# Six places instead of four for raw expert weights in a graph attention and mixture-of-experts kernel

## The diff under test

The number of raw places goes from four to six. The new place 4 lies in the memory of the value rows `uv`, behind the second halves of the rings of split parts, and the new place 5 behind `eo_lo`, over memory that the attention's masks and sums used. The first five units use places 0, 1, 2, 0, 1 as before; from unit 5 on the places are filled in the cycle 3, 4, 2, 0, 1, 5. One wait is added on the queue of SyncE, ahead of the first unit that uses place 5 (unit 10): for the last of the attention's hidden values.

```diff
--- before.py
+++ after.py
@@ -69,11 +69,12 @@
 UN = E * HID // P
 UPE = HID // P
 WUP, WDN = 2 * KT * P, D
-RAW, UPR, DNR = 4, 8, 10
+RAW, UPR, DNR = 6, 8, 10
 HR = 3
 LAG = 2
 AHEAD = 8
-RAW_OF = (0, 1, 2, 0, 1, 3, 2) + tuple((0, 1, 3, 2)[u % 4] for u in range(UN - 7))
+RAW_CYCLE = (3, 4, 2, 0, 1, 5)
+RAW_OF = (0, 1, 2, 0, 1) + tuple(RAW_CYCLE[u % RAW] for u in range(UN - 5))
 RAW_USE = [RAW_OF[:u + 1].count(RAW_OF[u]) for u in range(UN)]
 RAW_BEFORE = [max((v for v in range(u) if RAW_OF[v] == RAW_OF[u]), default=None) for u in range(UN)]
 
@@ -124,7 +125,7 @@
         ws_lo = keep("ws_lo", [P, KT, D], F32R, S)
         S.close()
         W = ctx
-        w_raw = keep("w_raw", [P, RAW // 2, WUP + WDN], F32, W)
+        w_raw = keep("w_raw", [P, 2, WUP + WDN], F32, W)
         up_hi = keep("up_hi", [P, UPR1, WUP], F32R, W)
         up_lo = keep("up_lo", [P, UPR1, WUP], F32R, W)
         dn_hi = keep("dn_hi", [P, DNR1, WDN], F32R, W)
@@ -194,6 +195,7 @@
         up_lo2 = keep("up_lo2", [P, UPR - UPR1, WUP], F32R, S)
         dn_hi2 = keep("dn_hi2", [P, DNR - DNR1, WDN], F32R, S)
         dn_lo2 = keep("dn_lo2", [P, DNR - DNR1, WDN], F32R, S)
+        w_raw4 = keep("w_raw4", [P, WUP + WDN], F32, S)
         S.close()
         uv = keep("uv", [P, NT, H, PARTS * Q2], BF16)
         rank = keep("rank", [P, E], F32)
@@ -222,6 +224,7 @@
         S = ExitStack()
         eo_hi = keep("eo_hi", [PLACES, D], F32R, S)
         eo_lo = keep("eo_lo", [PLACES, D], F32R, S)
+        w_raw5 = keep("w_raw5", [P, WUP + WDN], F32, S)
         S.close()
         mask = keep("mask", [P, RING, BJ, R], F8)
         S = ExitStack()
@@ -408,7 +411,7 @@
 
         def raw_at(u):
 
-            return (w_raw[:, 0], w_raw[:, 1], w_raw2[:], w_raw3[:])[RAW_OF[u]]
+            return (w_raw[:, 0], w_raw[:, 1], w_raw2[:], w_raw3[:], w_raw4[:], w_raw5[:])[RAW_OF[u]]
 
         def places(u):
 
@@ -1005,6 +1008,8 @@
             sp.wait_ge(batch_done, SLOTS)
             sp.wait_ge(av_ready, NG * RT)
             for u in range(5, UN):
+                if u == RAW_OF.index(5):
+                    sp.wait_ge(hid_ok, NG + 1)
                 load_w(u)
 
             ov = out.rearrange("(t p) d -> p t d", p=P)
```

## The program it belongs to

```python
x = x + elu(attention(layernorm(x), adj) @ W_out + b_out)
z = layernorm(x)
scores = z @ Wg.T                                   # 8 experts
top_scores, top_idx = top_k(scores, 2)
gating = scatter(softmax(top_scores), top_idx)
h1, h2 = z @ W1[e].T, z @ W2[e].T                   # 1024 hidden values for each expert
y = sum_e gating[:, e] * ((silu(h1) * h2) @ W3[e].T)
x = x + y
```

## The kernel as it stood

| | before |
|---|---|
| median of 3 runs | 375.13 us |
| span of the profiled execution, slowest core | 373.9 us |
| spans of the 8 cores | 365.7 to 373.9 us |
| TensorE busy | 347.3 us (93%) |
| VectorE busy | 312.8 us (84%) |
| ScalarE busy | 262.1 us (70%) |
| DMA, raw weights: transfers, median from issue to landing | 64, 6.9 us |
| DMA, mean over the span | 163 GB/s |

### Profiler output for the unedited kernel

The page is one execution under the profiler, slowest core; times in us unless marked ns, Lnnn a source line. Parts: engine busy times, 40 slices in busy tenths (PEclk is TensorE's granted clock), DMA queues, the critical chain, the costliest instruction groups (busy, mean ns, idle before and its releaser), DMA issues.

```text
span 373.9 us, 6224 instructions; the slowest of 8 cores (365.7 to 373.9 us)
## 1 busy us (share of the span) xinstructions
PE 347.3 (93%) x2190; PEld 285.6 (76%) x2190; DVE 312.8 (84%) x543; ACT 262.1 (70%) x487; POOL 134.8 (36%) x115
## 2 busy tenths in 40 slices
PE   7899999959999799999788999989999999999993
PEld 7896789958989678884554787878888888787782
DVE  1877389998999998898878798889889898898852
ACT  1544277977889999995286567758786887778740
POOL 1251122799997989999024800000000000000000
PEclk9998999999999989998978999999999999999999
DMA  5967300001001017820760889969999999989801
GB/s 124 325 131 43 44 3 0 2 0 16 22 18 21 14 20 203 213 90 0 215 209 3 253 261 320 334 213 274 306 337 294 323 296 307 319 257 323 307 2 63
DMA packets 18135, 60.80 MB, mean 163 GB/s; under 512 B 4257, under 2 KB 6321, under 8 KB 18098
## 3 DMA queue, kind: packets, MB, share of 16 engines
q1 hardware_dynamic: 15986, 59.81, 52.4%
q0 software_dynamic: 2112, 0.52, 2.5%
HBM read 61.36 MB, written 0.54 MB: 166 GB/s over the span
## 4 chain that ended last, share of the span: by engine, by line
PE 41%; DMA 17%; DVE 17%; POOL 14%; issue 6%; ACT 3%; SPq 1%; POOLq 1%; DVEq 0%
DMA w_raw<-ffn_w 14%; POOL mask L1060 10%; PE bank L1317 7%; PE bank L1319 6%; PE bank L1318 6%; DMA xall<-x 4%; PE bank L1377 3%; DVE up_lo L677 3%; DVE mask L624 2%; DVE uvr L599 2%; POOL uv L1067 2%; ACT up_hi L1139 2%; DVE uvf L576 2%; PE bank L1392 1%; PE bank L1595 1%
## 5 line engine op out<-in xcount | busy, mean ns | idle before, releaser
L1060 POOL TENSOR_SCALAR mask<-s_bc,s_neg 128x256 uint8<-128x256 f32 x64 | 89.0, 1405 | 5.2 <-PE bank L1377 5.2
L677 DVE TENSOR_TENSOR up_lo<-w_raw,up_hi 128x1024 fp32r<-128x1024 f32 x62 | 77.2, 1246 | 15.0 <-ACT up_hi L1139 14.7
L1139 ACT CAST up_hi<-w_raw 128x1024 fp32r<-128x1024 f32 x64 | 67.4, 1053 | 28.5 <-DMA w_raw<-ffn_w 27.0
L1123 ACT ACTIVATE mask<-s_bc,s_big 128x256 fp8e5<-128x256 f32 x170 | 71.3, 497 | 5.3 <-PE bank L1377 5.3
L1377 PE MATMUL bank<-uv,mask 128*128 128x198 bf16 x512 | 56.1, 256 | 7.2 <-DVE mask L624 4.7
L1377 PEld LDWEIGHTS bank<-uv,mask 128*128 128x128 fp8e5 x512 | 46.6, 100 | 19.3 <-issue 6.8
L1317 PE MATMUL bank<-up_hi,Xe_hi 128*128 128x512 f32 x128 | 51.5, 402 | 4.3 <-DVE Xe_lo L792 2.7
L1319 PE MATMUL bank<-up_hi,Xe_lo 128*128 128x512 f32 x128 | 50.3, 393 | 0.0
L1318 PE MATMUL bank<-up_lo,Xe_hi 128*128 128x512 f32 x128 | 50.2, 392 | 0.0
L1140 ACT CAST dn_hi<-w_raw 128x512 fp32r<-128x512 f32 x64 | 39.6, 620 | 0.0
L680 DVE TENSOR_TENSOR dn_lo<-w_raw,dn_hi 128x512 fp32r<-128x512 f32 x56 | 38.3, 684 | 0.0
(11 more groups left out here) (203 smaller groups left out, 678.2 us busy)
## 6 DMA issues: line engine op xcount, KB each, us to landing
w_raw<-ffn_w SPq DMA_DIRECT2D x64, 768.0 KB, 6.9
xall<-x SPq DMA_DIRECT2D x4, 512.0 KB, 8.8
xall<-x SPq DMA_DIRECT2D x2, 1024.0 KB, 16.5
s_bc<-s_rows SPq DMA_DIRECT2D x16, 128.0 KB, 3.9
w_seqT<-W_seqT SPq DMA_DIRECT2D x1, 1024.0 KB, 13.1
w_out<-W_out SPq DMA_DIRECT2D x1, 1024.0 KB
adj<-adjT POOLq DMA_DIRECT2D x4, 128.0 KB, 7.7
acc<-x SPq DMA_DIRECT2D x1, 512.0 KB
```

The costliest lines, as they stand in the source:

```text
L677: nc.vector.tensor_tensor(ul, raw_at(u)[:, 0:WUP], uh.bitcast(F32), ALU.subtract).then_inc(up_lo_ok, 1)
L1060: nc.gpsimd.tensor_scalar(mask[:, n % RING, k, :].bitcast(U8), s1_bc[:, h % S1_RING, :], s2_neg[:, BJ * b + k, h:h + 1], float(ONE8), ALU. ...
L1123: last = nc.scalar.activation(mask[:, n % RING, k, :], s1_bc[:, h % S1_RING, :], ACT.Relu, scale=BIG, bias=s2_big[:, BJ * b + k, h:h + 1], ...
L1139: nc.scalar.copy(uh, raw_at(u)[:, 0:WUP]).then_inc(up_hi_ok, 1)
```

## Timing with the edit

Run time went down by 0.55%.

| | before | after |
|---|---|---|
| median of 20 runs each | 374.51 us | 372.32 us |
| ratio to before, with its 95% interval | | 0.9945 (0.9928 to 0.9963) |
| span of the profiled execution, slowest core | 373.9 us (core 1) | 370.7 us (core 0) |
| TensorE busy | 347.3 us | 348.9 us |
| raw weights: median from issue to landing | 6.9 us | 6.8 us |

The kernel is faster by 0.55%, about 2.1 us. In some executions of either kernel the cores of one die run slower; the medians count them, the ratio doesn't. The pages give the span and, of the chain of work that ended last, the share of each engine; first the kernel before, then the one after. DMA's share of that chain falls from 17% to 2%.

The account below looks back on a forecast made before the run. The prediction took TensorE to bound the experts' stage, with weight transfers binding only in two stretches worth 3.46 us. Winning about 2.4 of that gave 375.13 - 2.4 = 372.7 us, range 370.6 to 375.5.

Parts of the forecast that it names:

- TensorE bounds the stage, and only its gaps can be won: Experts' stage: TensorE's idle time, 1.83 us (213 to 245) and 1.63 us (305 to 360), 3.46 in all, is the most winnable.
- A gain of 2.4 us of the 3.46: Experts' stage: about 2.4 us of TensorE's 3.46 us of idle time comes back, giving 372.7 us.
- ScalarE's long waits lie mostly in slack: Experts' stage: ScalarE's 24.1 us of raw-weight waits nearly vanish, VectorE's 14.5 us shrink, but most of that lies in slack.
- Two units' head start, not a higher rate, is what the depth brings: Raw-weight queue: DMA engines run at 0.92 or more until 305 us, so depth brings only two units' head start.
- With four a landing of 9.26 us is longer than three units of TensorE's pace, with six it is covered: Raw transfers in the chain, 8.13 and 9.26 us: four places don't cover a 9.26 us landing, six do.
- The way to the other side: Ahead of the output projection: unit 6's early transfer stretches unit 3's from 5.42 to 8.13 us, adding 2.7 us, giving 377.8 us.

## Looking back

### Why the prediction was right, and where it wasn't

**The main cause.** The kernel got faster by 0.55% (374.51 to 372.32 us) because TensorE no longer waits for raw weights that were sent for too late. With four places, the experts' stage took 166.9 to 171.2 us on the eight cores; with more places it takes 166.1 to 166.5 on all of them. Two runs show that it is the time from release to landing. With four places and half of each transfer left out, the transfers land in 3.5 instead of 6.9 us, and the stage has the same 166.1 to 166.5 us. With a single extra place and whole transfers it has them too. Beside a kernel before of 373.38 us these two took 372.31 and 372.34 us.

**TensorE bounds the stage, and only its gaps can be won.** Right. The forecast took TensorE's idle time of 1.83 us (213 to 245) and 1.63 us (305 to 360) as the most that could come back, 3.46 us, and expected 2.4 of it. The medians differ by 2.2 us. As a bound, though, the 3.46 us were too low: between fixed marks in TensorE's program the slowest cores differ by 1.74 us around the first stretch (216 to 257) and by 2.28 from 317 to the end, 4.0 us. Of idle time, the kernel before had only 1.33 and 1.63 us from 216 to 257 and from 317 to 360, the kernel after none in the same parts of its program. So about 1 us of the loss was recorded as busy time. The Trainium skill (Perfetto Trace Analysis, "Identifying the Most-Contended Engine") says that the busy share of the matmuls is no good measure of how near TensorE is to its peak, because they are pipelined; the trace agrees, with 2.96 us of idle time against 4.0 us won.

**A gain of 2.4 us of the 3.46.** Close to the measured 2.2, but partly by luck. The share had no term behind it; the slowest core's stage shrank by 4.1 us, and the time followed by half of that for a reason that the forecast didn't have (below). The gain also differed between comparisons: in one, five places took 1.0 us off 373.38 us; in another, five took 1.8 and six 1.7 us off 375.41.

**ScalarE's long waits lie mostly in slack, in time that TensorE doesn't miss.** Right. On the slowest core its 24.1 us of waits for raw weights went to zero, and the stage shrank by 4.1 us, a sixth of that.

**"Two units' head start, not a higher rate, is what the depth brings."** The reason for this step failed, and its conclusion holds for about half of the gain. It rested on DMA shares of 0.92 and more, which looked as if the engines couldn't catch up later. With the extra depth given from unit 20 on only, thus without any head start, the engines moved 318 GB/s from 245 to 305 us (291 in the kernel before, and TensorE's pace takes 313), ScalarE waited for no transfer behind 260 us, and the late loss was gone while the early one stayed. With the extra depth up to unit 19 only, the early loss was gone, and 18.5 us of late waits were back on the slowest core. So in the traces each part of the stage needs the depth at the place where its own refills go out. In time the two parts aren't equal. Averaged over the eight cores, and as a median over the runs of one comparison, a core's span was 368.95 us before, 369.01 with depth from unit 20 on, 368.36 with depth up to unit 19 and 367.61 with five places throughout, each uncertain by about 0.2. The head start alone brought 0.6 of 1.3 us, the late depth alone nothing; it paid only on top of the head start, and why stays open. The Trainium skill (HBM Reference, "Specifications (TRN2)") gives about 358 GB/s as the share of a core when both cores of a pair read. The 318 GB/s over 60 us lie under it, as would be expected; single slices of 0.85 us reached 426, above it. An estimate from that page: a unit of 768 KB (786,432 bytes) takes 2.2 us at 358 GB/s, less than TensorE's 2.51, so there is room to catch up.

**"With four a landing of 9.26 us is longer than three units of TensorE's pace, with six it is covered."** Right in direction, but it oversized the need: five places cover it as well (373.57 us with five, 373.67 with six, side by side). The chain of the kernel before would have told (start us, us, what):

```profile
213.45 5.63 DMA w_raw<-ffn_w
219.10 1.06 ACT up_hi L1139
220.18 1.04 DVE up_lo L677
221.33 0.69 DVE dn_lo L680
222.09 8.13 DMA w_raw<-ffn_w
```

From the landing of the first transfer (213.45 and 5.63, so 219.08) to the next transfer into the same place (222.09) it is 3.0 us: a cast and two subtractions, beside which the second cast runs. With the median landing of 6.9 us a place is taken for 9.9 us, and four units at TensorE's pace of 2.51 us are 10.0 us: just enough, with nothing left for a longer landing. With the landing of 9.26 us it is taken for 12.3 us, which four don't cover and five, 12.5 us, do.

**The way to the other side: unit 6's earlier transfer slows unit 3's, which gates the output projection.** It didn't come. Unit 6 did go out before unit 3 had landed, at 177.2 to 181.1 us on the eight cores instead of 181.8 to 185.5. Yet unit 3's transfer took 4.1 to 7.3 us on the cores before and 4.2 to 6.2 us after.

**Why 4 us in the slowest cores made only 2.2 us of the time.** The time is that of the core for which start plus stage is longest. The start of the experts varies from core to core by more than the stage did, 198.7 to 206.4 us before and 198.5 to 204.4 after. Before, the core with the latest start (206.4) had a stage of 166.9 us and little to win. On average over the cores the stage fell by 2.3 us (168.5 to 166.3), close to the 2.2 us of the medians; with one profiled execution of each kernel, so close an agreement may be chance.

### What to carry to other kernels

The number of landing places is the time that a place is taken over the consumer's pace, rounded up, and it is the long landings that count, not the median one: here 12.3 over 2.51 asked for five, and the sixth brought nothing. Follow the chain from landing to release instead of adding up the casts and subtractions, since some of them overlap. Count only the gaps of the bounding engine as the gain, and measure them between fixed marks in its program rather than as idle time. A high DMA share doesn't say that a queue can't catch up: compare its best stretch in GB/s with what the consumer takes. And where the slowest of eight cores makes the time, average the spans of all cores over the runs to see a gain that the time alone hides.

### What the runs showed of the hardware that was not expected

One core's raw transfers can run far faster than the stage's average for a few microseconds. The DMA view of the kernel after, core 0, 178 to 212 us in 40 slices of 0.85 us:

```profile
GB/s 0 19 116 304 361 195 260 267 253 275 390 239 275 383 390 398 376 154 80 383 361 101 0 0 0 0 0 0 0 0 0 0 0 108 340 426 419 426 361 426
```

It reaches 426 GB/s from about 207 us on, when units 9 and 10 have just gone out (204.8 and 205.2 us), against 313 over the stretch from 213 to 245 us. Whether the other cores were quiet just then stays open.

The start of the experts follows the landing of unit 3 more than anything in the change. In the kernel after it landed at 180.28 us on core 1, whose experts began at 199.35, and at 184.05 on core 0, whose experts began at 204.38; in the kernel before, at 179.66 and 198.66 on core 4 and at 186.43 and 206.38 on core 2. On all 16 cores of the two profiles 19.0 to 20.3 us lie between. At most the last 1.3 us of that go with the granted clock from 187 to 200 us. It was 1.00, the level of 2.4 GHz throughout, on seven of them; there unit 3 landed at 179.5 to 183.5 us and the experts began 19.0 to 19.1 us later each time. On the others it was 0.69 to 0.91, a mean of times at 1.2 and 2.4 GHz, and the distance 19.0 to 20.3 us. That the landing is what sets the start is argued from this and from its place in the chain; no run here moved it alone.
